# Ternary copies and tile 1's dt at other steps, row statistics of two gate tiles on ScalarE and GpSimd

## The edit

The ternary copies move to steps 2, 5, 10 and 15 of tile 0 (they were at 1, 7, 11 and 15), the first own_delta copy to step 3, and tile 1's dt projection to pair 3. VectorE takes the row statistics of gate tiles 0 and 1 alone. Those of tiles 2 and 3 are made on ScalarE as a sum and a sum of squares, with the mean and the refinement on GpSimd; the sigmoid of these tiles moves to steps 51 to 55 and their product on GpSimd to group 14. The new buffers and semaphores are left out, as is the narrowing of `gate_rstd` to two tiles.

```diff
 RSTD_AT = 3
-POOL_GATE_AT = (8, 12)
+POOL_GATE_AT = (8, 14)
 
...
 
-ACT_FIRST = {"own_delta": 1, "seed": 10, "ternary": {1: 0, 7: 1, 11: 2, 15: 3}}
-SIGMOID_AT = {19: (0, 0), 20: (0, 1), 22: (0, 2), 24: (0, 3), 34: (1, 0), 36: (1, 1), 38: (1, 2), 40: (1, 3)}
+ACT_FIRST = {"own_delta": 3, "seed": 10, "ternary": {2: 0, 5: 1, 10: 2, 15: 3}}
+SIGMOID_AT = {19: (0, 0), 20: (0, 1), 22: (0, 2), 24: (0, 3), 51: (1, 0), 52: (1, 1), 53: (1, 2), 55: (1, 3)}
 DVE_FIRST = {"stats": 3}
...
              (1, 0, 1), (1, 0, 2), (1, 0, 3), (2, 0, 1), (2, 0, 2), (3, 0, 1), (2, 0, 3), (3, 0, 2), (3, 0, 3))
+EARLY_GATES = ET // 2
+LATE_ROWS_AT = {36: "sum", 41: "square", 45: "seed"}
+LATE_MEAN_AT, LATE_RSTD_AT = 10, 12
 KEEP_WARM_AT = {NP: 3, 2 * NP: 3}
 PE_SLOT = {"project_dt": 2, "turn_du": 7}
+FIRST_PROJECT_DT = 3
 FEED_AT = (27, 31)
...
 
-                pool.wait_ge(s_moments[0], ET)
-                pool.tensor_scalar(half_var[0][:], moments[0][:, :, 1], EPS, -0.5, ALU.add, ALU.mult).then_inc(s_newton[0], 1)
+                pool.wait_ge(s_moments[0], EARLY_GATES)
+                pool.tensor_scalar(half_var[0][:, 0:EARLY_GATES], moments[0][:, 0:EARLY_GATES, 1], EPS, -0.5, ALU.add, ALU.mult).then_inc(s_newton[0], 1)
                 pool.wait_ge(s_seed[0], 1)
...
+
+            def late_rstd():
+
+                pool.wait_ge(s_late_row, 2 * (ET - EARLY_GATES))
+                pool.tensor_scalar(late_half[:], late_square[:], -0.5 / L, -0.5 * EPS, ALU.mult, ALU.add).then_inc(s_late_newton, 1)
+                pool.wait_ge(s_late_seed, 1)
+                pool.tensor_tensor(late_tmp[:], late_seed[:], late_seed[:], ALU.mult).then_inc(s_late_newton, 1)
+                pool.wait_ge(s_late_newton, 2)
+                pool.tensor_tensor(late_tmp[:], late_tmp[:], late_half[:], ALU.mult).then_inc(s_late_newton, 1)
+                pool.wait_ge(s_late_newton, 3)
+                pool.tensor_scalar(late_tmp[:], late_tmp[:], 1.5, None, ALU.add).then_inc(s_late_newton, 1)
+                pool.wait_ge(s_late_newton, 4)
+                pool.tensor_tensor(rstd[0][:, EARLY_GATES:], late_tmp[:], late_seed[:], ALU.mult).then_inc(s_late_newton, 1)
+                pool.wait_ge(s_late_newton, 5)
+                pool.tensor_tensor(neg_shift[:, EARLY_GATES:], late_neg_mean[:], rstd[0][:, EARLY_GATES:],
+                                   ALU.mult).then_inc(s_late_newton, 1)
 
...
                     gate_rstd()
+                if group == LATE_MEAN_AT:
+                    pool.wait_ge(s_late_row, ET - EARLY_GATES)
+                    pool.tensor_scalar(late_neg_mean[:], late_sum[:], -1.0 / L, None, ALU.mult).then_inc(s_late_mean, 1)
+                if group == LATE_RSTD_AT:
+                    late_rstd()
                 if group in POOL_GATE_AT:
...
 
+            def late_rows(stage):
+                act.wait_ge(ld_rows, 16)
+                if stage == "seed":
+                    act.wait_ge(s_late_row, 2 * (ET - EARLY_GATES))
+                    act.activation(late_ln_var[:], late_square[:], ACT.Ln, bias=eps[:], scale=1.0 / L).then_inc(s_late_log, 1)
+                    act.wait_ge(s_late_log, 1)
+                    act.activation(late_seed[:], late_ln_var[:], ACT.Exp, scale=-0.5).then_inc(s_late_seed, 1)
+                    return
+                for i, e in enumerate(range(EARLY_GATES, ET)):
+                    if stage == "sum":
+                        act.activation(row_scratch[:, i, :], gate[:, e, :], ACT.Copy,
+                                       accum_out=late_sum[:, i:i + 1]).then_inc(s_late_row, 1)
+                    else:
+                        act.wait_ge(s_late_row, ET - EARLY_GATES)
+                        act.wait_ge(s_late_mean, 1)
+                        act.activation(row_scratch[:, i, :], gate[:, e, :], ACT.Square, bias=late_neg_mean[:, i:i + 1],
+                                       accum_out=late_square[:, i:i + 1]).then_inc(s_late_row, 1)
+
             def sigmoid(half, stage):
...
                 if stage == 0:
-                    act.wait_ge(s_newton[0], NEWTON + 3)
+                    if half == 0:
+                        act.wait_ge(s_newton[0], NEWTON + 3)
+                    else:
+                        act.wait_ge(s_late_newton, 6)
                     for e in range(tiles.start, tiles.stop):
...
                     if n == ACT_FIRST["seed"]:
-                        seed_rstd(0, ET)
+                        seed_rstd(0, EARLY_GATES)
                     if n in ACT_FIRST["ternary"]:
                         copy_ternary(ACT_FIRST["ternary"][n])
+                if k in LATE_ROWS_AT:
+                    late_rows(LATE_ROWS_AT[k])
                 if k in SIGMOID_AT:
...
                 if et + 1 < ET:
-                    if p == PE_SLOT["project_dt"]:
+                    if p == (PE_SLOT["project_dt"] if et > 0 else FIRST_PROJECT_DT):
                         project_dt(et + 1)
...
                                          ALU.mult, accum_out=row_sum[:, e:e + 1]).then_inc(s_ternary, 1)
-            gate_stats_of(range(0, ET - 1))
+            gate_stats_of(range(EARLY_GATES))
             for piece in range(len(pieces(0))):
...
                 if et == 0 and n == DVE_FIRST["stats"]:
-                    gate_stats_of(range(ET - 1, ET))
-                    gate_moments(range(ET))
+                    gate_moments(range(EARLY_GATES))
                 if et > 0 and k < STEPS and n == DVE_SLOT["take_y" if et < ET - 1 else "last_take_y"]:
```

More of the change, by code:

```diff
@@ L185, in build @@
         neg_rstd = sb("neg_rstd", [P, ET])
+        row_scratch = sb("row_scratch", [P, ET - EARLY_GATES, L])
+        late_sum = sb("late_sum", [P, ET - EARLY_GATES])
+        late_square = sb("late_square", [P, ET - EARLY_GATES])
+        late_neg_mean = sb("late_neg_mean", [P, ET - EARLY_GATES])
+        late_ln_var = sb("late_ln_var", [P, ET - EARLY_GATES])
+        late_seed = sb("late_seed", [P, ET - EARLY_GATES])
+        late_half = sb("late_half", [P, ET - EARLY_GATES])
+        late_tmp = sb("late_tmp", [P, ET - EARLY_GATES])
         neg_shift = sb("neg_shift", [P, ET])
@@ L259, in build @@
         s_centred = sem("s_centred")
+        s_late_row = sem("s_late_row")
+        s_late_mean = sem("s_late_mean")
+        s_late_log = sem("s_late_log")
+        s_late_seed = sem("s_late_seed")
+        s_late_newton = sem("s_late_newton")
         s_sigma = sem("s_sigma")
@@ L365, in gate_rstd @@
             def gate_rstd():
-                pool.wait_ge(s_moments[0], ET)
-                pool.tensor_scalar(half_var[0][:], moments[0][:, :, 1], EPS, -0.5, ALU.add, ALU.mult).then_inc(s_newton[0], 1)
+                pool.wait_ge(s_moments[0], EARLY_GATES)
+                pool.tensor_scalar(half_var[0][:, 0:EARLY_GATES], moments[0][:, 0:EARLY_GATES, 1], EPS, -0.5, ALU.add, ALU.mult).then_inc(s_newton[0], 1)
                 pool.wait_ge(s_seed[0], 1)
-                pool.tensor_tensor(r_tmp[0][:], r_seed[0][:], r_seed[0][:], ALU.mult).then_inc(s_newton[0], 1)
+                pool.tensor_tensor(r_tmp[0][:, 0:EARLY_GATES], r_seed[0][:, 0:EARLY_GATES], r_seed[0][:, 0:EARLY_GATES], ALU.mult).then_inc(s_newton[0], 1)
@@ L371, in gate_rstd @@
                 pool.wait_ge(s_newton[0], 2)
-                pool.tensor_tensor(r_tmp[0][:], r_tmp[0][:], half_var[0][:], ALU.mult).then_inc(s_newton[0], 1)
+                pool.tensor_tensor(r_tmp[0][:, 0:EARLY_GATES], r_tmp[0][:, 0:EARLY_GATES], half_var[0][:, 0:EARLY_GATES], ALU.mult).then_inc(s_newton[0], 1)
                 pool.wait_ge(s_newton[0], 3)
-                pool.tensor_scalar(r_tmp[0][:], r_tmp[0][:], 1.5, None, ALU.add).then_inc(s_newton[0], 1)
+                pool.tensor_scalar(r_tmp[0][:, 0:EARLY_GATES], r_tmp[0][:, 0:EARLY_GATES], 1.5, None, ALU.add).then_inc(s_newton[0], 1)
@@ L375, in gate_rstd @@
                 pool.wait_ge(s_newton[0], 4)
-                pool.tensor_tensor(rstd[0][:], r_tmp[0][:], r_seed[0][:], ALU.mult).then_inc(s_newton[0], 1)
+                pool.tensor_tensor(rstd[0][:, 0:EARLY_GATES], r_tmp[0][:, 0:EARLY_GATES], r_seed[0][:, 0:EARLY_GATES], ALU.mult).then_inc(s_newton[0], 1)
                 pool.wait_ge(s_newton[0], 5)
-                pool.tensor_scalar(neg_rstd[:], rstd[0][:], -1.0, None, ALU.mult).then_inc(s_newton[0], 1)
+                pool.tensor_scalar(neg_rstd[:, 0:EARLY_GATES], rstd[0][:, 0:EARLY_GATES], -1.0, None, ALU.mult).then_inc(s_newton[0], 1)
@@ L379, in gate_rstd @@
                 pool.wait_ge(s_newton[0], 6)
-                pool.tensor_tensor(neg_shift[:], moments[0][:, :, 0], neg_rstd[:], ALU.mult).then_inc(s_newton[0], 1)
+                pool.tensor_tensor(neg_shift[:, 0:EARLY_GATES], moments[0][:, 0:EARLY_GATES, 0], neg_rstd[:, 0:EARLY_GATES], ALU.mult).then_inc(s_newton[0], 1)
+            def late_rstd():
[12 more added lines that the diff above has]
+                                   ALU.mult).then_inc(s_late_newton, 1)
```

## What the kernel has to compute

```python
x = x + ssm(ctx, layernorm(x))
x = x + layernorm(x) @ ternary_quantize(weight).T + bias

def ssm(h, z):                    # 512 channels, 16 states, 512 positions
    u = silu(conv4(in_proj_w @ h) + conv_b)
    dt_lo, Bm, Cm = split(x_proj_w @ u)
    delta = softplus(dt_proj_w @ dt_lo + dt_proj_b)
    for t: state = state * exp(delta[t] * A) + (delta[t] * u[t]) * Bm[t]
           y[t] = state @ Cm[t]
    return (y + D * u) * silu(z)  # z: rows of layernorm(x), read as channels
```

## Where the time went without the edit

| | us |
|---|---|
| median of 3 runs (lowest to highest) | 126.43 (126.36 to 126.48) |
| the profiled execution, its own time | 125.52 |
| its span (slowest core) | 123.7 |
| spans of the 8 cores | 122.2 to 123.7 |
| PE busy | 106.5 (86%) |
| DVE busy | 101.8 (82%) |
| POOL busy | 91.1 (74%) |
| ACT busy | 84.9 (69%) |

### One profiled run, no edit

How to read it: one execution, slowest core, us unless ns; L and a number is a source line. 1 busy time by engine, 2 the same in 40 slices (tenths; PEclk the granted TensorE clock), 3 DMA queues, 4 the chain that set the end, 5 groups by cost and what they waited for, 6 DMA issues and landing times. The chain is left out here.

```text
span 123.7 us, 1625 instructions; the slowest of 8 cores (122.2 to 123.7 us)
## 1 busy us (share of the span) xinstructions
PE 106.5 (86%) x456; PEld 79.2 (64%) x456; DVE 101.8 (82%) x268; ACT 84.9 (69%) x199; POOL 91.1 (74%) x60
## 2 busy tenths in 40 slices
PE   6999969968947099999949999996699999999990
PEld 6974236846545099786727885864568788678630
DVE  2048989898687926899699999999999999999582
ACT  4035977879996370999995999995999897221110
POOL 0026994989994999899187999987999985783300
PEclk9999999999999756999995899999999999999999
DMA  4984440399998610000000000000000000000004
GB/s 88 224 295 152 159 180 3 99 249 128 359 293 179 112 40 0 0 5 0 0 0 0 0 3 0 0 0 3 0 8 0 0 0 0 3 0 0 0 0 170
DMA packets 3531, 8.51 MB, mean 69 GB/s; under 512 B 273, under 2 KB 817, under 8 KB 3522
## 3 DMA queue, kind: packets, MB, share of 16 engines
q1 hardware_dynamic: 3522, 8.41, 24.6%
HBM read 7.85 MB, written 0.56 MB: 68 GB/s over the span
## 5 line engine op out<-in xcount | busy, mean ns | idle before, releaser
L340 POOL TENSOR_TENSOR drive<-du,b_rows 128x1024 f32<-128x1024 f32 x16 | 37.6, 2358 | 2.1 <-DVE du L830 2.1
L661 PE MATMUL early_drive<-diag_b,duT 128*128 128x256 f32 x128 | 35.0, 401 | 4.8 <-DVE early_decay L848 4.2
L354 POOL TENSOR_TENSOR weighted<-weighted,c_rows 128x1024 f32<-128x1024 f32 (+1 forms) x13 | 28.5, 2193 | 7.2 <-DVE weighted L869 7.0
L684 PE MATMUL y_sum<-weighted,front 128*128 128x256 f32 x128 | 32.8, 389 | 0.0
L848 DVE SCALAR_TENSOR_TENSOR early_decay<-early_decay,early_drive 128x256 f32<-128x256 f32 x64 | 25.8, 413 | 8.3 <-PE early_drive L661 5.7
L494 ACT ACTIVATE decay<-own_delta,a_pos 128x256 f32<-128x256 f32 x64 | 29.5, 463 | 3.6 <-DVE weighted L869 3.0
L478 ACT ACTIVATE early_decay<-reach,a_pos 128x256 f32<-128x256 f32 x64 | 31.5, 497 | 0.0
L661 PEld LDWEIGHTS early_drive<-diag_b,duT 128*128 128x128 f32 x128 | 24.1, 199 | 10.1 <-DVE early_decay L848 6.1
L869 DVE TENSOR_TENSOR_SCAN weighted<-decay,drive 128x512 f32<-128x512 f32 x24 | 29.2, 1218 | 0.0
L684 PEld LDWEIGHTS y_sum<-weighted,front 128*128 128x128 f32 x128 | 24.5, 195 | 5.7 <-issue 2.5
L696 PE MATMUL y_sum<-front,abs_w 128*128 128x128 f32 x32 | 7.7, 329 | 6.0 <-ACT ternary L520 6.0
(11 more groups left out here) (110 smaller groups left out, 150.6 us busy)
## 6 DMA issues: line engine op xcount, KB each, us to landing
c_rows<-bc_scratch SPq DMA_DIRECT2D x4, 512.0 KB, 13.8
b_rows<-bc_scratch SPq DMA_DIRECT2D x3, 512.0 KB, 9.8
w_ff<-in_w_ffn SPq DMA_DIRECT2D x1, 1024.0 KB, 7.9
gate<-in_rows SPq DMA_DIRECT2D x1, 1024.0 KB, 5.2
x1T<-in_xT SPq DMA_DIRECT2D x1, 512.0 KB, 18.7
out<-x1b SPq DMA_DIRECT2D x2, 256.0 KB, 2.1
front<-in_front SPq DMA_DIRECT2D x1, 450.5 KB, 6.8
front<-in_front SPq DMA_DIRECT2D x1, 397.0 KB, 3.7
```

The lines of the kernel that those rows point to most:

```text
L340: pool.tensor_tensor(drive[:, group % DRIVE_RING], du[:, et % 2, BEFORE:].unsqueeze(1).broadcast_to([P, GN, OWN]), b_rows[:, g * GN:(g + 1 ...
L354: pool.tensor_tensor(slot, slot, c_rows[:, g * GN + first:g * GN + last, :], ALU.mult).then_inc(s_pool_weighted, 1)
L661: last = pe.matmul(early_drive[:, pair % 2, c * PN * P:(c + 1) * PN * P], duT[:, et % 2, c, :], diag_b[:, g, c, j:j + PN, :].rearrange("p ...
L684: last = pe.matmul(y_sum[:, 0:OWN], ident, weighted[:, group % WEIGHTED_RING, pair % PG * PN + i, :], start=False, stop=(p == NP - 1 and i ...
```

## Timing with the edit

The kernel now needs 2.6% less time.

| | before | after |
|---|---|---|
| median, us (lowest to highest) | 126.46 (126.36 to 126.50), 4 runs | 123.41 (122.51 to 124.59), 4 runs |
| ratio | | 0.9737, 95% interval 0.9682 to 0.9792 |
| the profiled execution, its own time, us | 125.52 | 123.61 |
| its span, slowest core, us (all cores) | 123.7 (122.2 to 123.7) | 121.8 (119.4 to 121.8) |

The kernel is faster by 3.05 us by the medians; the interval of the ratio stands for 2.6 to 4.0 us. The highest of the four runs, 124.59 us, counts as a slow run, and the ratio leaves it out. The profiled execution of before was 0.9 us quicker than the median of before, so the two profiles lie only 1.9 us apart.

The account below looks back on a forecast made before the run. VectorE's stream of start sums and scans was taken to bound the kernel from 50 us on. From 126.4 us, less 4 at tile 0 and 0.3 for statistics, plus 1.2 in the tail, came about 123.3 us, range 121.9 to 125.2.

Parts of the forecast that it names:

- The stall at tile 0's end: End of tile 0: third ternary copy ahead of the own_delta copy lets TensorE turn, removing VectorE's 3.01 us wait.
- Earlier copies in steps 2 and 5: Tile 0: these ternary copies remove part of VectorE's shorter waits for early drives at steps 8 and 14, 1 us more.
- dt of tile 1 a pair later costs nothing: Tile 0: projecting tile 1's dt a pair later costs nothing while its logarithm stays in front of VectorE.
- Statistics off VectorE: One bn_stats and two bn_aggr leave VectorE, partly under a wait: a further few tenths, 0.3 us in the sum.
- The tail: After tile 3: GpSimd's late statistics await the seed, so a weighting ends after TensorE wants it; 1.2 us lost.
- ScalarE's added passes: Late: two Copy, two Square passes and four gate steps on ScalarE, one to four steps ahead of VectorE, mostly hide.

## Afterwards

### Why the prediction hit the time, and which of its terms were off

The main cause of the measured gain is one step: the third ternary copy on ScalarE moved from step 11 to step 10, in front of the own_delta copy that waits for VectorE's reach scan. With that step alone on the kernel before, the time fell from 125.95 to 120.99 us; with it alone taken back out of the change, the time was 126.56 us, 0.5% above the kernel before.

Below, a stretch is the time from the start of one tile's reach scan on VectorE to that of the next; a tile's reach scan stands in the middle of the tile before it.

- **Time.** 123.3 us was predicted, with 121.9 to 125.2 as the range; 123.41 us was measured. The direction and the two large mechanisms were right, but the terms of the sum were mis-sized: the stall at tile 0's end was worth 5.0 us and not 3, the earlier copies in steps 2 and 5 brought no measurable gain and not 1 us, VectorE's lighter load gave nothing at the front and not 0.3 us, and the tail behind tile 3 lost 1.67 us and not 1.2. The errors cancel, so that the hit to 0.1 us is luck.
- **The stall at tile 0's end (3 us).** The mechanism was right, the size too small. ScalarE's order held the copy, the copy held TensorE, TensorE's order held the early drive, VectorE stood 3.01 us. The Trainium skill, "PSUM — Partial Sum Buffer", section "Engine vs sequencer instructions", says that ScalarE's queue is strict first in, first out and that matmuls start in program order. The trace agrees: before, the copy started 0.28 us behind the own_delta copy, and TensorE's next turn 0.65 us behind the copy. What was missed is how much else hung on the gap. On the profiled core VectorE's idle time before its start sums, from the reach scan of tile 1 to that of tile 2, was 5.1 us before (3.5 us for TensorE, 1.6 us for ScalarE) and 0.8 us with the third copy alone in step 10, and the stretch fell from 24.09 to 20.12 us in the median of the cores (24.86 to 20.12 on the slowest of before). The stall was not the order alone: with the statistics moved and all copies at their old steps, one core kept its granted clock at 1.00 behind the same gap of TensorE, and there VectorE stood 1.25 us and not 3.01, and the stretch took 22.43 us; on the other seven, whose clock fell, it took 24.08 to 25.41 us. An estimate from this one core puts 2.3 us of the slowest core's 4.7 us on the order and 2.4 us on TensorE's lower clock behind the gap.
- **Earlier copies in steps 2 and 5 (1 us more).** This step failed. The new places at the front other than the third copy's, taken together, do shorten the stretch to tile 1's reach scan by 0.9 us (16.18 to 15.25 us): with the statistics left as they were, VectorE's waits of 1.03 and 1.20 us for early drives at steps 6 and 8 went, and one of 2.08 us for ScalarE came in at step 7. But the third copy stayed in step 10, so TensorE now idles 2.78 us before it, and on 6 of the 8 cores of the changed kernel the granted clock of 40 to 45 us was 0.66 to 0.73; the next stretch is then 21.1 to 21.3 us. The two cores that stayed at 1.00 had the same gap, took 20.1 us and so kept the 0.9 us. With the whole front moved and the statistics left as they were, the kernel took 121.37 us, no better than 120.99 us with the third copy alone. On the profiled core the turn that the third copy takes had ended at 36.99 us, 3.0 us before ScalarE started the copy (40.00 us), so as far as TensorE goes a step ahead of 10 was open to it; none was tried.
- **dt of tile 1 a pair later costs nothing.** It was not tested by itself. In the changed kernel VectorE waited 1.67 us for ScalarE's early decay at step 7 (2.08 us with the statistics left as they were), where it waited 1.03 us for TensorE's early drive at step 6 before; ScalarE had stood 0.83 us for a turn and 0.56 us for the dt projection shortly ahead of it. How much is owed to the dt projection, and how much to the copy in step 5, stays open.
- **Statistics off VectorE (0.3 us).** This gave nothing at the front. With the statistics moved and the front as before, the stretch to tile 1's reach scan was 16.18 us, against 16.17 before; VectorE waited for TensorE in the time that it no longer spent. The one gain that goes with the late part of the change (statistics, sigmoid and gate product of tiles 2 and 3) is small: the stretch from tile 2's reach scan to tile 3's was 19.48 or 19.49 us in every kernel with it and 19.63 to 19.83 us without.
- **The tail (1.2 us lost).** The mechanism was right, the size a little small: the time from tile 3's reach scan to the last `take_y` grew from 29.78 to 31.45 us, 1.67 us, on every core alike. TensorE's 1.04 us of waiting for the weighting is in it. GpSimd's wait of 4.38 us for the late seed (of the reciprocal root for tiles 2 and 3, in ScalarE's step 45) began the delay. With the seed three steps earlier the time from the reach scan to `take_y` was 30.56 us; with the gate product on GpSimd one group later besides, it was 29.59 us, and the kernel took 120.79 us. That ScalarE's added passes would mostly hide was right: they were all still in place there.

So the late part of the change is a loss where it stands: with it alone the kernel was 0.84% slower than before (127.22 us).

### What to carry to other kernels

In an engine that issues in order, place a copy that another engine needs in front of an operation that waits, not behind it; the trace shows such a place as a long idle time of a third engine, released by an operation that came right after someone else's wait. Moving further operations earlier need not help when the next one in the chain stays where it is: here it left a gap of 2.78 us before it, behind which TensorE's clock fell on most cores. Work that is moved off a full engine has to be followed to where its result is awaited: here the places of a seed of 0.5 us on ScalarE and of a gate product cost 1.7 us at the end, because GpSimd waited 4.38 us for the seed with its drives and weightings still to do.

### What the runs showed of the hardware

TensorE's clock fell behind short gaps. After a gap of 2.78 us a pair of turns took 0.63 us instead of 0.39 us and the early drive of a pair 1.91 us instead of 1.03 us, and the granted clock of 40 to 45 us was 0.50, the level of 1.2 GHz throughout, on two of the cores of the kernel that has the new places at the front and the statistics left on VectorE. With the third copy alone moved, where TensorE's longest gap from 26 to 45 us was 1.72 us, it stayed at 1.00, 2.4 GHz, on all 8 cores. The stretches of 40 to 45 us on the slowest core of the changed kernel and of the one with the third copy alone moved (start:end, busy us of each engine with its count, granted clock, DMA share, GB/s):

```profile
40.00:45.00 5.00, 4.37 (x21) 4.07 (x22) 4.93 (x14) 3.85 (x11) 4.40 (x8) 0.66 0.75 181
```

```profile
40.00:45.00 5.00, 3.55 (x23) 2.87 (x21) 5.00 (x15) 2.68 (x8) 5.00 (x4) 1.00 0.63 148
```

The same 2.78 us gap left two of eight cores of the changed kernel at 1.00, and a gap of 3.82 us left one of eight there with the third copy in its old place, so the time differs from core to core, and the slowest core counts. The Trainium skill, "TensorE: Matmul & The Clock Gate", section "What's actually happening", names the same two levels, 1.2 GHz for an idle array and 2.4 GHz for a busy one; 0.50 and 1.00 here agree.

On ScalarE a pass over 128 x 512 that also sums takes its place for 0.61 us in the changed kernel, from the start of one Copy pass (71.47 us) to that of the next (72.08 us); a Square pass takes its place for 0.71 us (78.88 to 79.59 us). The four added passes are 2.6 us, and with the seed three steps earlier and the gate product one group later the time from tile 3's reach scan to the last `take_y` was as short as before with all of them in place (29.59 against 29.78 us).
